# Input statistics, squarings and weight splits moved into the sixteen units of the graph stage

### What is the reference?

```python
h = relu(layernorm(x))                     # x: 32 batches x 256 nodes x 128 features
# first network: two graph layers, then a four-scale LSTM
h = relu(adj @ (h @ Wg0 + bg0))
h = relu(adj @ (h @ Wg1 + bg1))
for p in 1..4: h[every p-th node] = lstm_last(windows of p nodes)
x = x + h
h = relu(layernorm(x))
# second network
lam_max = eigvalsh(adj)[-1] + 1e-8         # largest eigenvalue
x = x + graph_transformer(h, 2*adj/lam_max - I, ...)
```

### Which lines change?

The sync engine issues adjT, then the first eighth of x, then the small constants, each with a semaphore of its own. LayerNorm's statistics are made for an eighth at a time: two eighths ahead of the units, the other six inside even units, with the reciprocal root on GpSimd. All sixteen squarings move into the units, one each; the stage that adds h keeps none. The weight splits move into units 5 to 8. The loops over units are unrolled. The biases take a broadcast of two tiles instead of four copies.

```diff
                 def _(sp):
-                    sp.dma_start(adj_sb[:], d["adj"]).then_inc(consts_loaded, 16)
-                    sp.dma_start(adjT[:], d["adjT"]).then_inc(consts_loaded, 16)
...
+                    sp.dma_start(adjT[:], d["adjT"]).then_inc(adjT_loaded, 16)
+                    x_chunk(0)
+                    sp.dma_start(adj_sb[:], d["adj"]).then_inc(adj_loaded, 16)
...
                 def _(pool):
+                    rstd_of_chunk(pool, 0)
+                    pool.wait_ge(eig, 3)
+                    nc.gpsimd.partition_all_reduce(norm_all[:], norms[:], P, RMAX).then_inc(eig, 1)
+                    split_u(0)
+                    rstd_of_chunk(pool, 1)
+                    split_u(1)
+                    for unit in range(UNITS):
+                        if unit + 2 < UNITS:
+                            split_u(unit + 2)
+                        if unit % 2 == 0 and unit // 2 + 2 < CHUNKS:
+                            rstd_of_chunk(pool, unit // 2 + 2)
+                        if 0 <= unit - W_FIRST < W_PARTS:
+                            split_w(unit - W_FIRST)
...
                 def _(dve):
+                    def moments_x(c):
+                        dve.wait_ge(x_loaded[c], 16)
+                        for k in range(c * CHUNK, (c + 1) * CHUNK):
+                            last = nc.vector.bn_stats(bn[:, k, :], X[:, k, :])
+                        last.then_inc(ln0_stats.sem, 1)
+                        dve.wait_ge(ln0_stats.sem, ln0_stats.done(c, 1))
+                        moments_of(dve, bn[:, c * CHUNK:(c + 1) * CHUNK, :], mo0[:, c, :, :], ln0_stats, c, 1)
...
-                    for c in range(TILES // CHUNK):
-                        dve.wait_ge(x_loaded[c], 16)
-                        for k in range(c * CHUNK, (c + 1) * CHUNK):
-                            last = nc.vector.bn_stats(bn[:, k, :], X[:, k, :])
-                        last.then_inc(bn_made, 1)
-                        dve_squaring(dve, c)
-                    dve.wait_ge(bn_made, TILES // CHUNK)
-                    layernorm_stats(dve, None, 1)
-                    dve_squaring(dve, EARLY - 1)
...
-                        if more > 1:
+                        if unit + 2 < UNITS:
                             take_a0(unit + 2)
-                        if more:
+                        if unit + 1 < UNITS:
                             make_h1(unit + 1)
+                        dve_squaring(dve, unit)
+                        if par == 0 and unit // 2 + 2 < CHUNKS:
+                            moments_x(unit // 2 + 2)
...
                 def _(act):
                     def make_u(unit, par):
+                        act.wait_ge(ln0_rstd.sem, ln0_rstd.done(unit // 2))
                         act.wait_ge(u_lo.sem, u_lo.done(unit - 1))
...
-                    def body(unit, par, back, more):
-                        if more > 1:
+                    def body(unit, par):
+                        if unit + 2 < UNITS:
                             make_u(unit + 2, par)
-                        if back:
+                        if unit > 0:
                             make_hi(unit - 1, 1 - par)
...
                         nc.scalar.activation(A1[0][:], ps[:, PS_A1, :], ACT.Copy).then_inc(a1_hi.sem, 1)
-                        if more:
+                        if unit + 1 < UNITS:
                             make_h1(unit + 1)
+                        act_squaring(act, unit, LT)
+                        if 0 <= unit - W_FIRST < W_PARTS:
+                            split_w(unit - W_FIRST)
...
                 def _(pe):
-                    def body(unit, par, back, more):
-                        if back:
+                    def body(unit, par):
+                        if unit > 0:
                             weights1(unit - 1)
-                        if more:
+                        if unit + 1 < UNITS:
                             weights0(unit + 1)
+                        pe_square(pe, unit)
                         pe.wait_ge(h1_lo.sem, h1_lo.done(unit))
                         pe.wait_ge(a1_lo.sem, a1_lo.done(unit - 1))
                         graph(h1[0], h1[1], PS_A1).then_inc(a1_mm.sem, 1)
-                        if more > 1:
+                        pe_trace(pe, unit)
+                        if unit + 2 < UNITS:
                             graph_u(unit + 2, par)
...
# the stage that adds h
-                    with dve.Fori(0, LATE) as g:
-                        dve_squaring(dve, g + EARLY)
+                    with dve.Fori(0, UNITS // 2) as g:
                         add(g, 0)
                         add(g, 1)
...
-                    with act.Fori(0, LATE) as g:
-                        act_squaring(act, g + EARLY, sq_junk)
...
-                    turn(0, 0)
-                    pe_trace(pe, EARLY)
-                    turn(0, 1)
-                    with pe.Fori(0, LATE - 1) as g:
-                        pe_square(pe, g + EARLY)
-                        turn(g + 1, 0)
-                        pe_trace(pe, g + (EARLY + 1))
-                        turn(g + 1, 1)
...
+                    with pe.Fori(0, UNITS // 2) as g:
+                        turn(g, 0)
+                        turn(g, 1)
```

More of the change, by code:

```diff
@@ L22 @@
 CHUNK = 8
+CHUNKS = NB * T // P // CHUNK
 EPS = 1e-5
@@ L104, in build @@
         ones = sb("ones", [P, P])
-        minus_half = sb("minus_half", [P, UT])
-        eps = sb("eps", [P, UT])
+        minus_half = sb("minus_half", [P, CHUNK])
+        eps = sb("eps", [P, CHUNK])
         rows = sb("rows", [P, 9, D])
@@ L112, in build @@
         bn = sb("bn", [P, TILES, 6])
+        mo0 = sb("mo0", [P, CHUNKS, 6, CHUNK])
         mean2 = sb("mean2", [P, TILES])
@@ L123, in row @@
             return rows[:, n, :].unsqueeze(1).broadcast_to([P, tiles, D])
-        x_loaded = [sem(f"x_loaded{c}") for c in range(TILES // CHUNK)]
-        consts_loaded = sem("consts_loaded")
+        x_loaded = [sem(f"x_loaded{c}") for c in range(CHUNKS)]
         weights_loaded = sem("weights_loaded")
@@ L180, in moments_of, with rstd_of_chunk @@
                                            ALU.add).then_inc(made.sem, 1)
+        ln0_stats = count("ln0_stats", 4)
+        ln0_rstd = count("ln0_rstd", 3)
+        def rstd_of_chunk(pool, c):
+            tiles = slice(c * CHUNK, (c + 1) * CHUNK)
+            pool.wait_ge(ln0_stats.sem, ln0_stats.done(c))
+            nc.gpsimd.tensor_tensor(var[:, tiles], mo0[:, c, VAR, :], eps[:], ALU.add).then_inc(ln0_rstd.sem, 1)
+            pool.wait_ge(ln0_rstd.sem, ln0_rstd.done(c, 1))
+            nc.gpsimd.tensor_tensor(rstd[:, tiles], var[:, tiles], minus_half[:], ALU.pow).then_inc(ln0_rstd.sem, 1)
+            pool.wait_ge(ln0_rstd.sem, ln0_rstd.done(c, 2))
+            nc.gpsimd.tensor_tensor(nmr[:, tiles], mo0[:, c, NMEAN, :], rstd[:, tiles],
+                                    ALU.mult).then_inc(ln0_rstd.sem, 1)
         lstm_ctx = top.enter_context(ExitStack())
@@ L203, in build @@
         PS_TR, PS_SQ = 6, 7
-        EARLY = TILES // CHUNK + 1
-        LATE = SQUARINGS - EARLY
-        assert LATE == UNITS // 2 - 1
+        assert SQUARINGS == UNITS
         def pe_product(pe, lhs, sem, value):
@@ L249, in build @@
             rowsum_b = sb("rowsum_b", [P, 2, T], F32, ctx)
-            bias0 = sb("bias0", [P, UT, D], F32, ctx)
+            bias0 = sb("bias0", [P, 2, D], F32, ctx)
             norms = sb("norms", [P, 2], F32, ctx)
@@ L264, in build @@
             y1 = sb("y1", [P, 2, UB, T], F32, ctx)
+            adj_loaded = sem("adj_loaded")
+            adjT_loaded = sem("adjT_loaded")
+            gcn_loaded = sem("gcn_loaded")
+            row_mm = sem("row_mm")
+            row_out = sem("row_out")
+            bias0_made = sem("bias0_made")
             u_made = count("u_made")
@@ L285, in build @@
             W_PARTS = 4
+            W_FIRST = 5
             part = MAX_SKIP * 4 * D * 2 // W_PARTS
@@ L294, in w_raw_part @@
                 return W_raw[:, n // 2, n % 2 * part:(n % 2 + 1) * part]
-            PS_A0, PS_W0, PS_A1, PS_W1 = 1, 2, 3, 4
+            PS_ROW, PS_A0, PS_W0, PS_A1, PS_W1 = 0, 1, 2, 3, 4
             with nc.Block() as block:
@@ L300, in _, with x_chunk @@
                 def _(sp):
-                    sp.dma_start(adj_sb[:], d["adj"]).then_inc(consts_loaded, 16)
-                    sp.dma_start(adjT[:], d["adjT"]).then_inc(consts_loaded, 16)
-                    for c in range(TILES // CHUNK):
+                    def x_chunk(c):
                         tiles = slice(c * CHUNK, (c + 1) * CHUNK)
                         sp.dma_start(X[:, tiles, :], d["x"][:, tiles, :]).then_inc(x_loaded[c], 16)
[L306 to L309, removed]
+                    sp.dma_start(adjT[:], d["adjT"]).then_inc(adjT_loaded, 16)
+                    x_chunk(0)
+                    sp.dma_start(adj_sb[:], d["adj"]).then_inc(adj_loaded, 16)
+                    sp.dma_start(Wg[:], d["Wg"]).then_inc(gcn_loaded, 16)
```

(159 more changed lines are left out.)

17 lines of the change are left out of this document (6 added, 11 removed).

### What does the profiler show before the change?

One profiled execution on the slowest core, in us unless ns is written; L12 is line 12 of the kernel. 1 busy time (PEld: TensorE's weight loads), 2 busy tenths in 40 slices (PEclk: granted clock), 3 DMA queues, 4 the chain that ended last, 5 costly groups with the idle time before them and its releaser, 6 DMA issues.

```text
span 939.4 us, 19936 instructions
## 1 busy us (share of the span) xinstructions
PE 818.4 (87%) x7056; PEld 652.5 (69%) x7056; DVE 678.3 (72%) x1492; ACT 616.6 (66%) x1206; POOL 337.1 (36%) x358
## 2 busy tenths in 40 slices
PE   2669987899999999967279999999999999997993
PEld 2558876677788877755257777777777777775662
DVE  4639995987777777657446777777777777774996
ACT  1568867975756665523357777777777777775674
POOL 0322210000000000048133555555555555553876
PEclk9979998999999999979689999999999999998997
DMA  8000000000000000000000000000000000000012
GB/s 330 20 0 1 0 0 1 1 0 1 1 1 1 0 1 1 1 0 0 1 1 2 2 2 1 0 0 0 0 0 0 0 0 0 1 2 1 35 67 79
DMA packets 5805, 13.00 MB, mean 14 GB/s; under 512 B 896, under 2 KB 2048, under 8 KB 5504
## 3 DMA queue, kind: packets, MB, share of 16 engines
q1 hardware_dynamic: 5760, 12.41, 3.5%
HBM read 8.21 MB, written 4.19 MB: 13 GB/s over the span
## 4 chain that ended last, share of the span: by engine, by line
PE 13%; issue 10%; DVE 10%; POOL 10%; ACT 7%; DVEq 0%; POOLq 0%; ACTq 0%
PE ps L1433 3%; PE ps L1418 2%; ACT z L1090 2%; ACT prob L1109 2%; ACT probT L1116 2%; POOL rs L967 2%; POOL z L976 1%; PE ps L1408 1%; PE ps L1340 1%; POOL X L1003 1%; POOL x L978 1%; POOL V L990 1%; PE ps L1353 1%; DVE bn L1317 1%; POOL V L992 1%
## 5 line engine op out<-in xcount | busy, mean ns | idle before, releaser
L620 PE MATMUL ps<-Hhi,WX 128*128 128x512 f32 (+2 forms) x460 | 152.9, 398 | 9.2 <-ACT go_l L662 4.7
L733 POOL TENSOR_TENSOR h_sum<-Hhi,Hlo 128x512 f32 x16 | 31.1, 1954 | 284.2 <-PEq L76 280.4
L1109 ACT ACTIVATE prob<-ps,negmax 128x256 f32<-128x256 f32 x256 | 100.1, 479 | 24.4 <-DVE negmax L1234 24.4
L1240 DVE TENSOR_TENSOR probT<-ps,probT 128x1024 f16<-128x1024 f32 x64 | 78.3, 1223 | 48.8 <-ACT probT L1116 48.5
L620 PEld LDWEIGHTS ps<-Hhi,WX 128*128 128x128 f32 x460 | 87.5, 190 | 34.1 <-ACT go_l L662 10.9
L620 PE MATMUL ps<-Hlo,WX 128*128 128x512 f32 (+2 forms) x230 | 90.7, 394 | 0.0
L1433 PE MATMUL ps<-V,probT 128*128 128x33 bf16 x2560 | 74.9, 177 | 16.6 <-DVE probT L1240 13.3
L1234 DVE TENSOR_REDUCE negmax<-ps 128x4 f32<-128x1024 f32 x64 | 78.0, 1220 | 14.3 <-PE ps L1408 13.6
L1433 PEld LDWEIGHTS ps<-V,probT 128*128 128x128 f16 x2560 | 70.1, 96 | 25.7 <-DVE probT L1240 13.5
L662 ACT ACTIVATE gi_l<-ps,bias 128x512 f32<-128x512 f32 (+2 forms) x66 | 44.5, 675 | 57.2 <-PE ps L620 55.5
L620 PE MATMUL ps<-hhi_l,WH 128*128 128x512 f32 (+2 forms) x256 | 73.6, 389 | 3.0 <-DVE hhi_l L709 3.0
(11 more groups left out here) (191 smaller groups left out, 2149.7 us busy)
## 6 DMA issues: line engine op xcount, KB each, us to landing
X<-in_x SPq DMA_DIRECT2D x8, 512.0 KB, 8.9
out<-res SPq DMA_DIRECT2D x16, 256.0 KB, 2.0
W_raw<-in_Wih SPq DMA_DIRECT2D x1, 1024.0 KB, 12.4
W_raw<-in_Whh SPq DMA_DIRECT2D x1, 1024.0 KB, 13.3
rows<-in_rows SPq DMA_DIRECT2D x1, 576.0 KB, 14.9
adj_sb<-in_adj SPq DMA_DIRECT2D x1, 256.0 KB, 2.7
adjT<-in_adjT SPq DMA_DIRECT2D x1, 256.0 KB, 2.9
W<-in_W SPq DMA_DIRECT2D x2, 128.0 KB, 9.1
```

The costliest lines, as they stand in the source:

```text
L620: return nc.tensor.matmul(ps[:, 4 * L + g, 0:N], W[:, w, p - 1, g * P:(g + 1) * P], v, start=start, stop=stop)
L1109: last = nc.scalar.activation(prob[:, s % 2, h, :], scores(s)[:, h, :], ACT.Exp, bias=negmax[:, s % 2, h:h + 1])
L1240: nc.vector.tensor_tensor(lo, ps[:, PS_T:PS_T + 2, :].rearrange("p a b -> p (a b)"), hi, ALU.subtract).then_inc(pT_lo.sem, 1)
```

### How fast was the old version?

| what | us |
|---|---|
| time before, median of 3 | 942.79 (941.96 to 944.43) |
| the profiled execution | 941.61, span 939.4 |
| busy in 80 to 100 (graph stage): PE, DVE, ACT, POOL | 20.00, 18.93, 17.80, 5.34 |
| busy in 420 to 450 (adding h): PE, DVE, ACT, POOL | 21.02, 23.88, 10.18, 23.38 |
| PE busy in 45 to 50, 50 to 55, 55 to 60 | 0.97, 0.48, 4.22 |
| granted clock of the same three | 0.80, 0.50, 0.50 |
| one `bn_stats` in the prologue, and all 64 | 0.277, 13.0 |
| DVE h_lo (L418) of one unit | 0.68 |
| graph_u of one unit, 12 matmuls (L519), 115.19 to 116.90 | 1.7 |
| one squaring on PE, 8 matmuls (L212), after the LSTM | 1.96 |
| POOL h_sum (L733), one, and all 16 | 1.954, 31.1 |
| last h_sum ends; last `bn_stats` of that stage ends | 445.35; 449.74 |

### Faster or slower?

Run time went up by 4.3%.

The changed kernel takes 984.23 us (median of 4 runs, 982.37 to 985.20) against 943.23 us before (median of 4): 1.043 times the time, 95% interval 1.041 to 1.045. It is 41 us slower.

The account below looks back on a forecast made before the run. The squaring's ring was to bound the graph stage at 8.7 us a unit: 39 us gained, 48, 4 and 6 lost, ending about 19 later; less 5 where h is added, 942.8 + 19 - 5, about 957 us, range 947 to 968.

Parts of the forecast that it names:

- the ring through the squaring: Graph stage: VectorE's reciprocal behind the A copy holds ScalarE's u, then graph_u; 8.7 us a round, 48 us over thirteen.
- the statistics "fit inside" the ring: Graph stage: VectorE's work, about 5 us plus 3 for statistics in even units, fits inside the 8.7 us round.
- The head start of 39 us: Prologue before the graph stage: mostly TensorE slack, now removed; graph_u(2) ends at 33 us instead of near 72, gaining 39.
- Weight splits, 4 us: Graph stage: weight splits on ScalarE lie in the squaring's ring, about 1 us in four units, costing 4.
- The last units, 6 us: End of the graph stage: the last two units carry squarings too, costing 6 us.
- the stage that adds h, 4 to 5 us gained: Stage bound by GpSimd's 31.1 us of sums: without squarings it loses waits and VectorE's lag at its end, gaining 4 to 5.

### Why was the prediction wrong?

The prediction was slower by 14 us, to 957; measured was slower by 41, 984. The direction and the ring through the squaring were right, the size was not. The step that failed most is the term for the earlier start: 39 us were counted as gained, and 18 were. The second is that the statistics "fit inside" the ring: they do on VectorE, but GpSimd's list was left out. In what follows, graph_u is the adjacency multiply that opens a unit, the A copy is VectorE's copy of its result, u is the unit's normalised input, which ScalarE makes together with its high part u_hi, and the split is GpSimd's making of the low part, which TensorE needs for graph_u.

**The main cause.** The change puts every squaring and every statistic into the units, and in the units each engine's list is in order. That closed two rings. In the first, VectorE takes the squaring's reciprocal only behind the A copy, ScalarE can't make the next u before it, and the next graph_u waits for that u. In the second, GpSimd's reciprocal root waits for VectorE's statistics, and the split stands behind the root. A unit of the graph stage now takes 9.4 us where it took 5.0: from the A copy of unit 2 to that of unit 15 the traces show 122.0 us after and 64.6 before, 57 us lost, against 18 gained by the earlier start. Moving VectorE's reciprocal ahead of the A copy and GpSimd's root behind the split, the work unchanged, brought the kernel from 984.2 to 962.7 us and these thirteen units from 122.0 to 100.6 us. So 21.6 us of the loss are order alone. Leaving the squarings out altogether, with the ring of the statistics still closed, gave 954.7 us and 101.7 us for the thirteen units: the two moves brought as much there as leaving out all the squarings.

The other 36 us that the thirteen units lost (100.6 against 64.6) were not taken apart. With both moves TensorE is busy for 27.0 us of four units that take 29.2, so its own list is then near the limit; a squaring is 1.9 us of matmuls there and 0.3 for its sum of squares, an estimated 28 us in thirteen units. The weight splits in four of them are in it too.

**The ring through the squaring: right.** The prediction gave 8.7 us for a round; the trace shows 8.2 us in units without statistics and 9.1 with, 8.65 on average while no weights are split. That the average meets 8.7 is partly luck: the ring as forecast is the 8.2, and the 9.1 is set by the other.

**Statistics "fit inside it": this step failed in its reason.** It counted 3 us of VectorE (2.5 measured, from 85.20 to 87.67 us) and left GpSimd's list out. There the root of the next eighth waits for those statistics and stands ahead of the split that TensorE needs: at 88.96 us u_hi was ready, at 89.94 the split started. The cost on top of the first ring is only 0.9 us in every second unit. But each ring hides the other. With the reciprocal moved alone the kernel took 977.1 us, and the units with statistics came to 10.2 us, 1.2 of them because TensorE's granted clock had fallen to 0.50 at graph_u. With the root moved alone it took 980.1, most of the gain in the units with weight splits; with both it took 962.7, at a granted clock of 1.00.

**The head start of 39 us: mis-sized, 18 measured.** The A copy of unit 2 was expected to move from about 72 to about 33 us; it moved from 67.2 to 49.3. Five of the missing 21 us are a wrong count backwards in the kernel before. Nearly all the rest is GpSimd's all-reduce of the row norms. In the kernel before GpSimd's next instruction behind it came 22.9 us later, and VectorE waited 1.2 us for its result; now the first split of u stands right behind it in the same list. With the all-reduce replaced by a plain multiply the first split started at 12.6 us, not 25.9, the A copy of unit 2 came at 33.8 us, where it had been forecast, and the kernel took 970.3 us. Of these 15.5 us 13.3 are the split's start, and 2.2 are matmuls of unit 1 that ran slower in the changed kernel (the first squaring took 3.24 us in place of 1.89).

**Weight splits, 4 us: too small.** Between the splits of u of units 7 and 11, where the weights are split, a round takes 10.85 us (43.4 for four), 2.2 more than without. ScalarE's 1.04 us were counted, GpSimd's 2.35 ahead of the split of u were not, and TensorE's granted clock fell to 0.57 from 110 to 114 us. With it the thirteen rounds lost 57 us where 52 were forecast.

**The last units, 6 us, and the stage that adds h, 4 to 5 us gained:** 5.1 and 2.9 measured. The sixteen sums of h now take 30.6 us from first to last and not 34.9, as forecast. But VectorE's lag behind them, which was to go, grew from 4.4 to 5.8 us. TensorE's granted clock is 0.55 from 460 to 480 us, where it was 1.00 in the kernel before (420 to 450 us of the same stage), and four transposes take 1.11 us and not 0.60; that the lag comes from this is argued, not shown.

In sum: forecast -39 +52 +6 -5 = +14; measured -17.9 +57.4 +5.1 -2.9 = +41.7. The two moves gave 21.6 us and the replaced all-reduce 13.9; no run has them together.

### What carries over to other kernels?

Work moved into a pipelined loop costs more than its busy time where an engine's list makes a later unit's first step wait for an earlier unit's side work. Walk each list, GpSimd's too, from the end of one round to the end of the next, and look for more than one ring: cut alone, one ring may give little, and the test of the cause is to cut them together. When a stage is moved earlier, ask for every instruction that used to lie in idle time what now stands behind it.

### What did the runs show of the hardware?

- A GpSimd all-reduce over the partitions shows 0.37 us in the trace and cost 13 to 14 us here: 6.3 us ahead of it and 9.1 us behind it stand as idle time with no releaser. Holding the bulk loads back left 6.0 and 7.6 us. With a plain multiply in its place both gaps were gone. The Trainium skill, GPSIMD Engine Reference, section 2.1 Instruction dispatch, states that the first call of a freshly loaded kernel pays an instruction load of about 6 us that no profile instruction shows. The 6.3 us agree with it in size; that they are this load isn't shown, and that the 9.1 us behind are of the same kind was not tested. In the kernel before the all-reduce started 1.7 us after its input (11.40 to 13.07 us), with GpSimd idle since 2.6 us; that the rest had passed in that idle time is argued, not shown.
- TensorE came back from standing at half speed. With no squarings it stood 3.9 us ahead of graph_u, the granted clock then read 0.57 for 4 us, the lower level of 1.2 GHz for most of it, and the twelve matmuls came 0.21 us apart in place of 0.12. In the changed kernel graph_u of units 0 and 1 and the first squaring, at 27 to 45 us, ran at that slow spacing too, while the granted clock of that stretch reads 1.00: there only the spacing tells.
- With the root moved behind it, GpSimd's split of u took 2.05 us in place of 1.27 in every second unit. Each of these long ones started while VectorE was writing Hlo, and none of the short ones did. With the reciprocal moved alone it was VectorE's h_lo that took 1.46 us in place of 0.68, at 75.92 us, beside the split of 75.54 to 76.82.
